# Query and key projections of a grouped cross attention with 128 stationary columns in place of 96

**Trace summary.** The page is one execution under the profiler, slowest core; times in us unless marked ns, Lnnn a source line. Parts: engine busy times, 40 slices in busy tenths (PEclk is TensorE's granted clock), DMA queues, the critical chain, the costliest instruction groups (busy, mean ns, idle before and its releaser), DMA issues.

```text
span 746.8 us, 11976 instructions
## 1 busy us (share of the span) xinstructions
PE 677.1 (91%) x4968; PEld 511.6 (69%) x4968; DVE 378.3 (51%) x740; ACT 273.5 (37%) x431; POOL 69.1 (9%) x66
## 2 busy tenths in 40 slices
PE   7768988988779898597999999899999999999996
PEld 3547756544557544576578867799987987996763
DVE  2675548435774525652701055665754674663324
ACT  0645433324434433335323232344442542452200
POOL 1008600220001300000100000000000001000001
PEclk9979999999999999989999999999999999999999
DMA  8810030000103007000002200100000000000000
GB/s 267 271 57 1 2 113 2 1 1 0 57 2 114 17 0 282 1 2 1 1 1 87 83 1 0 57 2 1 1 1 2 1 1 1 1 1 2 1 29 28
DMA packets 14902, 27.84 MB, mean 37 GB/s; under 512 B 2305, under 2 KB 4609, under 8 KB 14849
## 3 DMA queue, kind: packets, MB, share of 16 engines
q1 hardware_dynamic: 14848, 27.08, 10.7%
HBM read 26.03 MB, written 1.05 MB: 36 GB/s over the span
## 4 chain that ended last, share of the span: by engine, by line
PE 78%; DVE 13%; ACT 4%; issue 2%; SPq 1%; DMA 1%; POOL 0%; POOLq 0%; DVEq 0%
PE psum L1192 13%; PE psum L1440 11%; PE psum L1430 6%; PE psum L1198 5%; PE psum L1474 5%; PE psum L1200 5%; PE psum L1199 5%; PE psum L1420 3%; PE psum L1421 3%; PE psum L1422 3%; PE psum L1266 3%; DVE nmax L773 3%; PE psum L1259 2%; PE psum L1268 2%; PE psum L1290 2%
## 5 line engine op out<-in xcount | busy, mean ns | idle before, releaser
L1440 PE MATMUL psum<-att,wts 128*128 128x96 f32 x768 | 94.6, 273 | 0.0
L1440 PEld LDWEIGHTS psum<-att,wts 128*128 128x128 f32 x768 | 91.0, 192 | 1.0 <-issue 1.0
L922 DVE TENSOR_REDUCE xmax<-psum 128x1 f32<-128x768 f32 x64 | 61.2, 956 | 49.4 <-PE psum L1422 49.4
L1160 ACT ACTIVATE wts<-psum,xnb 128x768 f32<-128x768 f32 x64 | 57.5, 898 | 60.6 <-DVE xnb L923 60.2
L1049 ACT ACTIVATE att<-psum 128x1536 f32<-128x1536 f32 x32 | 46.4, 1449 | 72.3 <-PE psum L1270 72.3
L656 POOL TENSOR_TENSOR stats<-stats,powers 128x1 f32<-128x1 f32 x24 | 17.1, 711 | 569.9 <-DVE stats L675 569.9
L1266 PE MATMUL psum<-att 96*128 96x256 bf16 (+1 forms) x256 | 60.2, 252 | 5.2 <-ACT att L1049 4.1
L1268 PE MATMUL psum<-npartT,tables 96*128 96x256 bf16 (+1 forms) x256 | 58.3, 249 | 0.0
L1192 PE MATMUL psum<-wts,xT 128*128 128x512 f32 x128 | 56.7, 595 | 0.0
L1430 PE MATMUL psum<-identf,wts 128*128 128x128 f32 x384 | 52.6, 273 | 3.0 <-ACT wts L1160 3.0
L1169 ACT ACTIVATE wts<-psum 128x768 f32<-128x768 f32 x32 | 25.9, 810 | 72.8 <-PE psum L1430 72.7
(11 more groups left out here) (194 smaller groups left out, 1316.2 us busy)
## 6 DMA issues: line engine op xcount, KB each, us to landing
wts<-in_wxq SPq DMA_DIRECT2D x2, 1536.0 KB, 12.8
wts<-in_wxo SPq DMA_DIRECT2D x1, 3072.0 KB, 12.5
wts<-in_ctx SPq DMA_DIRECT2D x1, 2048.0 KB, 10.2
wts<-in_wo SPq DMA_DIRECT2D x2, 1024.0 KB, 9.9
wts<-in_wf SPq DMA_DIRECT2D x2, 1024.0 KB, 10.2
wts<-in_ctxT SPq DMA_DIRECT2D x1, 2048.0 KB, 7.9
wts<-in_wqkv SPq DMA_DIRECT2D x4, 384.0 KB, 5.7
xT<-in_xT SPq DMA_DIRECT2D x4, 256.0 KB, 5.2
```

What stands on the lines that cost most here:

```text
L922: link(V.reduce_max(xmax[:, u % 4:u % 4 + 1], ps[:, 0:KEYS], AX.X))
L1160: release(A.activation(xprob[:, u % 2, :], ps[:, 0:KEYS], ACT.Exp, bias=xnb[:, u % 4:u % 4 + 1], scale=float(XD) ** -0.5, accum_out=xden[: ...
L1440: ins = mm(ps[:, j * XD:(j + 1) * XD], xprobT[:, u % 2, i * P:(i + 1) * P], vx[:, t // TB * KT + i, kv * XD:(kv + 1) * XD], start=(i == 0) ...
```

**Timings so far.**

| what | value |
|---|---|
| median of 3 runs | 750.0 us (748.5 to 751.03) |
| the profiled execution's span | 746.8 us, mean granted TensorE clock 0.980 |
| PE busy over the span | 677.1 us (91%) |
| chain that ended last | PE 78%, DVE 13%, ACT 4% |
| 363.0 to 386.0 us (`ctxK`, and the end of self attention) | PE busy 23.00 us, DVE 5.17, ACT 4.16, clock 1.00 |
| 404.0 to 415.3 us (`latK`) | PE busy 11.30 us, DVE 1.17, ACT 3.28, clock 1.00 |
| 423.7 to 468.0 us (`xq`) | PE busy 44.30 us, DVE 23.60, ACT 12.10, clock 1.00 |
| 468.0 to 480.0 us (start of the scores) | PE busy 9.36 us, DVE 7.49, ACT 4.74 |
| slice from 280 to 299 us (context and `wxq` loads) | 282 GB/s; the two `wxq` loads of 1536 KB land in 12.8 us |

**Computes.**

```python
B, S, D, CTX, H, KV, HD = 2, 256, 512, 512, 16, 4, 96
G = H // KV
hidden = jnp.concatenate([context, latents], axis=1)
q = (latents @ Wq.T).reshape(b, q_len, H, HD)
k = (hidden @ Wk.T).reshape(b, s_len, KV, HD)
v = (hidden @ Wv.T).reshape(b, s_len, KV, HD)
q = q.transpose(0, 2, 1, 3).reshape(b, KV, G, q_len, HD)
scores = jnp.einsum('bkgqd,bksd->bkgqs', q, k) * HD ** -0.5
attn = jax.nn.softmax(scores, axis=-1)
out = jnp.einsum('bkgqs,bksd->bkgqd', attn, v)
out.reshape(b, H, q_len, HD).transpose(0, 2, 1, 3).reshape(b, q_len, H * HD) @ Wo.T
```

**Change tried.** A unit now takes 128 stationary columns: the 96 of one of the first three heads of a group, and a third (32) of the group's fourth head. `ctxK` has 6 units, `latK` 3, `xq` 12. The load lays the weight columns out in that order, in pieces of 96 and 32 floats (384 and 128 bytes) where it read whole rows. ScalarE copies the 32 rows of the fourth head out of PSUM to their place, 2 instructions more in each unit of `xq` and one more in each of the others, and VectorE's second copy of an `xq` unit waits for them. The splits of a query unit's weights are 128 columns wide per chunk. The scores and all behind them are as before.

```diff
+QC = XG - 1
+NQ = XKV * QC
+TAIL = P - XD
...
-    "batch1x": [2, 2, 5, 6, 15, 15, 19, 20],
+    "batch1x": [2, 2, 5, 6, 13, 13, 17, 18],
...
-               + [("ctxK", kv, b) for b in range(B) for kv in range(XKV)]
+               + [("ctxK", n, b) for b in range(B) for n in range(QC)]
...
-    s += [("wqsplit", 0), ("wqsplit", 1)] + [("latK", kv) for kv in range(XKV)] + [("latV", t) for t in range(NT)]
-    for h in range(XH):
-        s += [("xq", h)] + ([("wqsplit", h + 2)] if h + 2 < XH else [])
-        if h % 3 == 2 and h // 3 < XKV:
-            s.append(("ksplit", 0, h // 3))
-        if h >= XH - 2:
-            s.append(("qsplit", 0, h - (XH - 2)))
+    s += [("wqsplit", 0), ("wqsplit", 1)] + [("latK", n) for n in range(QC)] + [("latV", t) for t in range(NT)]
+    for n in range(NQ):
+        s += [("xq", n)] + ([("wqsplit", n + 2)] if n + 2 < NQ else [])
+        if n % QC == QC - 1:
+            s.append(("ksplit", 0, n // QC))
+        if n >= NQ - 2:
+            s.append(("qsplit", 0, n - (NQ - 2)))
...
+            def packed(dst, src, name):
+
+                for c in range(src.shape[1]):
+                    d = dst[:, c, :].rearrange("p (k n) -> p k n", n=P)
+                    w(d[:, :, 0:XD], src[:, c, 0:QC * XD].rearrange("p (k n) -> p k n", n=XD), name)
+                    w(d[:, :, XD:P], src[:, c, QC * XD:XG * XD].rearrange("p (k n) -> p k n", n=TAIL), name)
...
-            w(wxk, chunks("wxk"), "wxk")
+            packed(wxk, chunks("wxk"), "wxk")
...
-                w(wxq[i], chunks("wxq")[:, i * DC // 2:(i + 1) * DC // 2, :], "wxq")
+                for g in range(XKV):
+                    cols = slice(g * XG * XD, (g + 1) * XG * XD)
+                    packed(wxq[i][:, :, cols], chunks("wxq")[:, i * DC // 2:(i + 1) * DC // 2, cols], "wxq")
...
                 elif k == "xq":
-                    h = st[1]
+                    g, c = divmod(st[1], QC)
+                    h = g * XG + c
                     ps = filled(dve, st)
                     V.tensor_copy(qT[0][0:XD, h, :], ps[0:XD, 0:SEQ])
+
+                    dve.wait_ge(xqtail_ready, st[1] + 1)
                     release(V.tensor_copy(qT[1][0:XD, h, :], ps[0:XD, SEQ:T]), st)
...
-                        ins = A.activation(wqhigh[:, h % 2, 2 * i:2 * i + 2], wxq[i][:, :, h * XD:(h + 1) * XD], ACT.Copy)
+                        ins = A.activation(wqhigh[:, h % 2, 2 * i:2 * i + 2], wxq[i][:, :, h * P:(h + 1) * P], ACT.Copy)
                     ins.then_inc(wqhigh_ready, 1)
+                elif k == "xq":
+                    g, c = divmod(st[1], QC)
+                    ps = filled(act, st)
+                    rows = slice(c * TAIL, (c + 1) * TAIL)
+                    A.activation(qT[0][rows, g * XG + QC, :], ps[XD:P, 0:SEQ], ACT.Copy)
+                    A.activation(qT[1][rows, g * XG + QC, :], ps[XD:P, SEQ:T], ACT.Copy).then_inc(xqtail_ready, 1)
...
-                    cols = slice(h * XD, (h + 1) * XD)
-                    give(split_product(take(st)[0:XD, 0:T], [(wqhigh[:, h % 2, c, :], wxqlow[c // 2][:, c % 2, cols],
+                    cols = slice(h * P, (h + 1) * P)
+                    give(split_product(take(st)[:, 0:T], [(wqhigh[:, h % 2, c, :], wxqlow[c // 2][:, c % 2, cols],
                                                               xhigh[:, c, :], xlow[:, c, :]) for c in range(DC)]), st)
```

More of the change, by code:

```diff
@@ L369, in decoder_kernel @@
         att, chigh_r, klow_r, _, wqhigh_r, _ = sb_then(
-            "att", 76 * KB, ("chigh", 16 * KB), ("klow", 24 * KB), ("pad_vx", 18 * KB), ("wqhigh", 3 * KB),
-            ("pad_heads", 15 * KB))
+            "att", 76 * KB, ("chigh", 16 * KB), ("klow", 24 * KB), ("pad_vx", 18 * KB), ("wqhigh", 4 * KB),
+            ("pad_heads", 14 * KB))
         chigh = chigh_r[:, :].rearrange("p (c n) -> p c n", c=DC)
@@ L437, in decoder_kernel @@
         landed = {k: sem(f"landed_{k}") for k in loads}
-        LANDS = {"consts": 3, "x": 1, "scalars": 5, "wa0": 2, "bq1": 3, "wxk": 2, "wxq": 2, "wa1": 2, "route": 2}
+        LANDS = {"consts": 3, "x": 1, "scalars": 5, "wa0": 2, "bq1": 3, "wxk": 2 * DC + 1, "wxq": 2 * DC * XKV, "wa1": 2, "route": 2}
         def arrived(eng, name):
@@ L464, in decoder_kernel @@
         xhigh_ready = sem("xhigh_ready")
+        xqtail_ready = sem("xqtail_ready")
         khigh_ready = sem("khigh_ready")
@@ L600, in _ @@
             w(wxo, chunks("wxo"), "wxo")
-            filled(sp, ("xq", XH - 1))
+            filled(sp, ("xq", NQ - 1))
             w(wf1, chunks("wf1"), "wf1")
@@ L908, in _ @@
                         filled(dve, ("xscore",) + divmod(n * XG - XG - 1, XH))
-                    for h in range(g * XG, (g + 1) * XG):
+                    for c in range(QC):
                         if t == 0:
-                            released(dve, ("xq", h))
+                            released(dve, ("xq", g * QC + c))
                     link(V.tensor_copy(qhigh[0:XD, n % 2], q))
@@ L1100, in _ @@
                 elif k == "ctxK":
-                    _, kv, b = st
+                    _, n, b = st
                     ps = filled(act, st)
-                    release(A.activation(kT[0:XD, kv, b * KEYS:b * KEYS + CTX], ps[0:XD, 0:CTX], ACT.Copy), st)
+                    keys = slice(b * KEYS, b * KEYS + CTX)
+                    A.activation(kT[0:XD, n, keys], ps[0:XD, 0:CTX], ACT.Copy)
+                    release(A.activation(kT[n * TAIL:(n + 1) * TAIL, QC, keys], ps[XD:P, 0:CTX], ACT.Copy), st)
                 elif k == "ctxV":
@@ L1108, in _ @@
                 elif k == "latK":
-                    kv = st[1]
+                    n = st[1]
                     ps = filled(act, st)
-                    dst = kT[0:XD, kv, :].rearrange("p (b n) -> p b n", b=B)[:, :, CTX:KEYS]
-                    release(A.activation(dst, ps[0:XD, 0:T].rearrange("p (b n) -> p b n", b=B), ACT.Copy), st)
+                    body = kT[0:XD, n, :].rearrange("p (b n) -> p b n", b=B)[:, :, CTX:KEYS]
+                    tail = kT[n * TAIL:(n + 1) * TAIL, QC, :].rearrange("p (b n) -> p b n", b=B)[:, :, CTX:KEYS]
+                    A.activation(body, ps[0:XD, 0:T].rearrange("p (b n) -> p b n", b=B), ACT.Copy)
+                    release(A.activation(tail, ps[XD:P, 0:T].rearrange("p (b n) -> p b n", b=B), ACT.Copy), st)
                 elif k == "latV":
@@ L1147, in _ @@
                         filled(act, ("xscore", TB - 1, kv * XG + XG - 1))
-                    released(act, ("latK", kv))
+                    released(act, ("latK", min(kv, QC - 1)))
                     A.activation(khigh[0:XD, kv, :], keys_of(b, kv), ACT.Copy).then_inc(khigh_ready, 1)
@@ L1375, in _ @@
                 elif k == "ctxK":
-                    _, kv, b = st
-                    if kv == 0 and b == 0:
+                    _, n, b = st
+                    if n == 0 and b == 0:
                         pe.wait_ge(wsplit_ready, 1)
                         pe.wait_ge(csplit_ready, DC)
-                    rows, cols = slice(kv * XD, (kv + 1) * XD), slice(b * CTX, (b + 1) * CTX)
-                    give(split_product(take(st)[0:XD, 0:CTX], [(whigh[0][:, c, rows], wlow[0][:, c, rows],
+                    rows, cols = slice(n * P, (n + 1) * P), slice(b * CTX, (b + 1) * CTX)
+                    give(split_product(take(st)[:, 0:CTX], [(whigh[0][:, c, rows], wlow[0][:, c, rows],
                                                                 chigh[:, c, cols], clow[:, c, cols]) for c in range(DC)]), st)
@@ L1390, in _ @@
                 elif k == "latK":
-                    kv = st[1]
+                    n = st[1]
                     for t in range(NT):
                         released(pe, ("xT", 3, t))
-                    rows = slice(kv * XD, (kv + 1) * XD)
-                    give(split_product(take(st)[0:XD, 0:T], [(whigh[0][:, c, rows], wlow[0][:, c, rows],
+                    rows = slice(n * P, (n + 1) * P)
+                    give(split_product(take(st)[:, 0:T], [(whigh[0][:, c, rows], wlow[0][:, c, rows],
                                                               xhigh[:, c, :], xlow[:, c, :]) for c in range(DC)]), st)
@@ L1410, in _ @@
                     if t == 0 and h == 0:
-                        for q in [("latK", i) for i in range(XKV)] + [("latV", i) for i in range(NT)]:
+                        for q in [("latK", i) for i in range(QC)] + [("latV", i) for i in range(NT)]:
                             released(pe, q)
```

**Estimate beforehand.** TensorE was taken to set the pace where the change acts, busy through all 44.3 us of the query projection. 750.0 - 19.4 (matmuls removed) + 2.8 (given back) = 733.4 us, between 729 and 740.

**Outcome.** Change in run time: -2.5%.

The changed kernel takes 732.28 us (median of 4 runs, 729.26 to 734.36) against 750.33 us of the kernel before (4 runs, 748.5 to 751.03): a ratio of 0.9748 with a 95% interval from 0.9707 to 0.9789, about 18 us less. The profiled execution has a span of 731.7 us.

What follows compares the result with a forecast made beforehand.

Steps and rivals of the forecast that it cites:

- The main cause: Query projection, context and token keys: 84 matmuls go at 0.231 us each, 19.4 us removed, all on the path.
- The wider stationary operand: Changed matmuls on TensorE: the 188 ns load of 128 stationary columns should stay hidden behind 512 streamed columns.
- The just-in-time loop of the weight split: Query unit's copies, splits and subtractions: about 2.7 us with semaphores against 2.77 us of a TensorE unit; 1 us charged.
- The key split behind the last query unit: End of query projection: the last key split delays the first maximum of the scores by some 1.8 us.
- The packed load as the way to the other side: Query weight load: 12,288 small packets take 66 us; at twice the packet cost, about 773 us. Slower overall: 0.05.

**Why the prediction was right.**

The forecast was 733.4 us between 729 and 740, from 19.4 us removed and 2.8 us given back; measured were 732.28 us, 18.05 us less than before. The main cause is that TensorE, which sets the pace there, computes 84 matmuls fewer: the stretch that holds them became 20.36 us shorter, and with the 84 put back it was 19.05 us longer again. Point by point:

- **The main cause: 84 matmuls fewer on an engine that does not wait in the query projection.** The argument was that a matmul costs the distance of two starts, 0.231 us, whatever its record of 392 ns says, and that 84 of them go while the 512 streamed columns of each stay. The trace shows the stretch from the first context-key matmul to the first score matmul go from 104.70 to 84.34 us. With the 84 matmuls computed again in the changed kernel, and nothing else altered, that stretch took 103.39 us and the kernel 752.15 us, 1.001 (0.998 to 1.004) of the kernel before. With the change made to the keys alone the stretch was 8.69 us shorter than before, for 36 matmuls fewer. Taking the records' 392 ns instead would have forecast 33 us.
- **The wider stationary operand is hidden, and a little better than that.** The argument was that other matmuls of the kernel before, with 128 stationary columns and only 384 streamed, already start 0.173 us apart while their weights load in 188 ns. The starts of the changed matmuls are now 0.227 us apart. With the products of the changed kernel cut to 96 of the 128 columns they went back to 0.230 us, and the stretch was 0.76 us longer. The forecast took 0.231 us for all, and so missed 20.36 - 19.4 = 1.0 us of gain. The TensorE page of the Trainium skill ("TensorE: Matmul & The Clock Gate", Back-to-back issue gap) gives 512/2.4 + 2.5 = 216 ns as the isolated gap of a matmul with 512 streamed columns, and about 131 ns in a sustained stream of weight loads and matmuls. The trace has 227 to 231 ns in such a stream, more than either, and the measurement decides.
- **The just-in-time loop of the weight split: the term of 1 us was too much.** Behind each query unit ScalarE copies its tail and makes the high half of the weights of the unit after next, and VectorE the low half, all within the time of the unit between. The forecast had this loop at 2.7 us of the 2.77 us of a unit and charged 1 us for the edge. The trace has no wait of TensorE in the query projection. For the unit that starts at 434.27 us, VectorE's low half is done at 433.52 + 0.42 = 433.94 us, 0.33 us early; the unit before it starts at 431.55 us, so the loop takes about 2.4 us of 2.73. The two tail copies overlap (their starts are 0.28 us apart), so that ScalarE takes less than the sum of their lengths.
- **The key split behind the last query unit: the mechanism right, the size in part by luck, the consequence missed.** Forecast were 1.8 us more before the first maximum of the scores, all from this split; it starts 3.69 us after the first score matmul instead of 1.93, 1.76 us more. With the key splits alone moved ahead it started after 2.28 us, so the split's own share is 1.41 us; the other 0.35 us, which the forecast did not name here, are VectorE's second copy of the last unit waiting for the tail copies. What was missed is that TensorE, which waits 3.65 us there instead of 1.88, comes back at a granted clock of 0.52. Another 0.71 us goes, and the fourth maximum is 12.58 - 10.11 = 2.47 us late. With the key splits and the first two query splits moved ahead, the wait was 1.22 us, the clock stayed at 1.00 and the kernel took 728.21 us.
- **The packed load as the way to the other side: it was far away.** The strongest rival was that the query weights, now loaded in 12,288 small packets, come too late. Forecast at the old mean packet time of 86 ns were 66 us for them, and twice that, 132 us, in the bad case. The 32 issues ended 21.92 us after the first began, and the data was there by some 309 us. The need was set too early as well, at about 385 us: the first split of these weights starts at 401.94 us, and in the kernel before it started at 405.00 us.

The sum came out 1.1 us from the measurement because its misses are small and one goes against the others: 1.0 us more gain and 1.0 us of loop cost that is not there, less 0.7 us of half clock that is. That it is so close is partly luck, as the four runs alone lie 5.1 us apart.

What stays open is how much a fall of the clock costs. With the same wait of about 3.6 us the fourth maximum started 12.58, 13.35 and 13.92 us after the first score matmul in three kernels (the changed one, the one with the 84 matmuls put back, and the one cut to 96 columns), and with a wait of 2.23 us after 12.61 us. Each of these is one profiled execution, so that a difference between executions of the same kernel is not excluded. No run separates what sets the length of the slow stretch.

**What to carry to other kernels.**

Price a matmul in a stream by the distance of two starts, and look whether its stationary operand takes fewer columns than the 128 that others in the kernel take. Where the streamed columns set the pace, as here, filling the idle stationary columns takes out whole matmuls for the price of some copies on engines that wait anyway. Then look at what the shorter stage leaves behind its end: a step of another engine that was spread over more units can slide to the seam between two stages, and a wait of TensorE there costs its length and, if the clock falls, more. Half a repair of such a wait can bring nothing: with the key splits alone moved ahead the kernel took 734.0 us, with the first two query splits moved too 728.21 us.

**What was not expected of the hardware.**

- A stationary operand of 96 columns is dearer than one of 128: starts 0.230 to 0.231 us apart against 0.227 us, both with 512 columns streaming, although its weights load in 161 ns instead of 188.
- A wait of TensorE of 2.23 us was followed by 6.78 us at a granted clock of 0.52, one of 3.65 us by only 3.25 us; waits of 1.88 and 1.22 us at the same place left it at 1.00. The clock can fall before the wait is over: with the 2.23 us it fell some 2 us into it.
- Small packets were cheap: from 294 to 307 us, where nearly all that moves are query weights, the queue moved 8,906 packets and 2.20 MB in 84.6% of 16 engines' 13 us, 0.846 x 13 x 16 / 8906 = 20 ns and 247 bytes each, where the mean of before over all sizes was 86 ns. In bytes they are slow: that is 12.5 bytes per ns of an engine's busy time, where the same loads in whole rows before (281 to 318 us, with the context: 5.24 MB in 35.5% of 16 engines' 37 us) had 24.9. The DMA page of the Trainium skill ("DMA: Bandwidth & Descriptors", the table at its head) asks for 512 bytes and more for the line rate; these loads agree.
